# One product for all heads of the second attention's probabilities, the norm's floor on GpSimd, and a new order of the work

## The diff under test

The two halves' probabilities are held in one tile with two buffers, divided by one product of 1,024 columns with one reciprocal of 8 sums. The floor of the squared norm (`ssm`) goes from VectorE to GpSimd, right before the power that reads it. All lags, the places of all pieces within each engine's step, the first and last elements' pieces and the PSUM banks are set anew; waits that the new order implies or needs are dropped or added. The blocks below are those of the middle elements; the blocks for the first and last four change alike. The rest of the diff moves blocks without changing what they compute.

```diff
-        p1 = sb("p1", [P, 2, 4, P])
+        p1 = sb("p1", [P, 2, 2, 4, P])
-        sm1 = sb("sm1", [P, H1])
+        sm1 = sb("sm1", [P, 2, H1])
-        rs1_0, rs1_1 = psV[:, 320:324], psV[:, 324:328]
+        rs1 = psV[:, 320:328]
...
 # GpSimd
                 if live(t, "rn"):
                     k = t - LAG["rn"]
-                    pool.wait_ge(S["ssm"], signalled("ssm", k))
+                    pool.wait_ge(S["ss"], signalled("ss", k))
+                    nc.gpsimd.tensor_scalar(ssm[:, k % 2, :], ss[:, k % 2, :], 1e-24, None, ALU.max).then_inc(norm_floor, 1)
+                    pool.wait_ge(norm_floor, k + 1)
                     nc.gpsimd.tensor_tensor(rn[:, k % 2, :], ssm[:, k % 2, :], minus_half[:, 0:1], ALU.pow).then_inc(S["rn"], 1)
...
 # ScalarE (p1 alike, with half 1)
-                        last = nc.scalar.activation(p1[:, 0, c, :], PB["s1_0"][:, c * P:(c + 1) * P], ACT.Exp,
-                                                    bias=nmx1[:, k % 2, 0 + c:1 + c], accum_out=sm1[:, 0 + c:1 + c])
+                        last = nc.scalar.activation(p1[:, k % 2, 0, c, :], PB["s1_0"][:, c * P:(c + 1) * P], ACT.Exp,
+                                                    bias=nmx1[:, k % 2, 0 + c:1 + c], accum_out=sm1[:, k % 2, 0 + c:1 + c])
...
 # VectorE
-                if live(t, "ssm"):
-                    k = t - LAG["ssm"]
-                    ts(ssm[:, k % 2, :], ss[:, k % 2, :], 1e-24, None, ALU.max).then_inc(S["ssm"], 1)
-                    dve.wait_ge(S["p0"], signalled("p0", k))
-                    nc.vector.reciprocal(rs1_0[:, :], sm1[:, 0:4]).then_inc(S["rs1_0"], 1)
-                    dve.wait_ge(S["p1"], signalled("p1", k))
-                    nc.vector.reciprocal(rs1_1[:, :], sm1[:, 4:8]).then_inc(S["rs1_1"], 1)
-                    dve.wait_ge(S["rs1_0"], signalled("rs1_0", k))
-                    tt(p1[:, 0, :, :], p1[:, 0, :, :], bc(rs1_0[:, :], 2, P), ALU.mult).then_inc(S["pn0"], 1)
-                    dve.wait_ge(S["rs1_1"], signalled("rs1_1", k))
-                    tt(p1[:, 1, :, :], p1[:, 1, :, :], bc(rs1_1[:, :], 2, P), ALU.mult).then_inc(S["pn1"], 1)
+                    dve.wait_ge(S["p0"], signalled("p0", k))
+                    dve.wait_ge(S["p1"], signalled("p1", k))
+                    nc.vector.reciprocal(rs1[:, :], sm1[:, k % 2, :]).then_inc(S["rs1"], 1)
+                    dve.wait_ge(S["rs1"], signalled("rs1", k))
+                    tt(p1[:, k % 2, :, :, :], p1[:, k % 2, :, :, :], bc(rs1[:, :].rearrange("p (n c) -> p n c", n=2), 3, P), ALU.mult).then_inc(S["pn"], 1)
...
 # TensorE (pT0 alike, behind pT1, with half 0 and no wait for pn of its own)
-                    pe.wait_ge(S["pn1"], signalled("pn1", k))
+                    pe.wait_ge(S["pn"], signalled("pn", k))
+                    pe.wait_ge(S["vc"], signalled("vc", k))
                     for c in range(4):
-                        last = nc.tensor.transpose(PB["pT1"][:, c * P:(c + 1) * P], p1[:, 1, c, :], ident[:, :])
+                        last = nc.tensor.transpose(PB["pT1"][:, c * P:(c + 1) * P], p1[:, k % 2, 1, c, :], ident[:, :])
...
 # the lags of these pieces (all others are new too; LAG of a first piece, st_a, goes from 10 to 22)
-    "ssm": 15, "rn": 20, "p0": 14, "rs1_0": 16, "pn0": 16, "pT0": 15, "p1": 14, "rs1_1": 16, "pn1": 16, "pT1": 16,
+    "rn": 33, "p0": 26, "p1": 26, "rs1": 28, "pn": 28, "pT0": 27, "pT1": 27,
```

More of the change, by code:

```diff
@@ new lines, in step @@
+                if live(t, "bufc", LATE):
+                    k = t - LATE["bufc"]
+                    act.wait_ge(S["disp_mm"], signalled("disp_mm", k))
+                    nc.scalar.copy(bufT[:, :, (k % HELD) * CAP:(k % HELD + 1) * CAP], PB["disp_mm"][:, 0:ES].rearrange("p (e s) -> p e s", e=E)).then_inc(S["bufc"], 1)
+                if live(t, "p1", EARLY):
+                    k = t - EARLY["p1"]
+                    act.wait_ge(S["nmx"], signalled("nmx", k))
+                    for c in range(4):
+                        last = nc.scalar.activation(p1[:, k % 2, 1, c, :], PB["s1_1"][:, c * P:(c + 1) * P], ACT.Exp,
+                                                    bias=nmx1[:, k % 2, 4 + c:5 + c], accum_out=sm1[:, k % 2, 4 + c:5 + c])
+                    last.then_inc(S["p1"], 1)
@@ new lines, in step @@
+                if live(t, "e0h2c"):
+                    k = t - LAG["e0h2c"]
+                    nc.scalar.activation(hT[:, k % 2, 2, 0:160], PB["e0h2"][:, 0:160], ACT.Relu, bias=b1s[:, k, 2:3]).then_inc(S["e0h2c"], 1)
+                if live(t, "p1"):
+                    k = t - LAG["p1"]
+                    act.wait_ge(S["nmx"], signalled("nmx", k))
+                    for c in range(4):
+                        last = nc.scalar.activation(p1[:, k % 2, 1, c, :], PB["s1_1"][:, c * P:(c + 1) * P], ACT.Exp,
+                                                    bias=nmx1[:, k % 2, 4 + c:5 + c], accum_out=sm1[:, k % 2, 4 + c:5 + c])
+                    last.then_inc(S["p1"], 1)
@@ new lines, in step @@
+                if live(t, "p0", LATE):
+                    k = t - LATE["p0"]
+                    act.wait_ge(S["nmx"], signalled("nmx", k))
+                    for c in range(4):
+                        last = nc.scalar.activation(p1[:, k % 2, 0, c, :], PB["s1_0"][:, c * P:(c + 1) * P], ACT.Exp,
+                                                    bias=nmx1[:, k % 2, 0 + c:1 + c], accum_out=sm1[:, k % 2, 0 + c:1 + c])
+                    last.then_inc(S["p0"], 1)
+                if live(t, "p1", LATE):
+                    k = t - LATE["p1"]
+                    act.wait_ge(S["nmx"], signalled("nmx", k))
+                    for c in range(4):
+                        last = nc.scalar.activation(p1[:, k % 2, 1, c, :], PB["s1_1"][:, c * P:(c + 1) * P], ACT.Exp,
+                                                    bias=nmx1[:, k % 2, 4 + c:5 + c], accum_out=sm1[:, k % 2, 4 + c:5 + c])
+                    last.then_inc(S["p1"], 1)
@@ new lines, in step @@
+                if live(t, "p0"):
+                    k = t - LAG["p0"]
+                    act.wait_ge(S["nmx"], signalled("nmx", k))
+                    for c in range(4):
+                        last = nc.scalar.activation(p1[:, k % 2, 0, c, :], PB["s1_0"][:, c * P:(c + 1) * P], ACT.Exp,
+                                                    bias=nmx1[:, k % 2, 0 + c:1 + c], accum_out=sm1[:, k % 2, 0 + c:1 + c])
+                    last.then_inc(S["p0"], 1)
+                if live(t, "vc", EARLY):
+                    k = t - EARLY["vc"]
+                    act.wait_ge(S["v"], signalled("v", k))
+                    nc.scalar.copy(v1[:, k % 3, :], PB["v"][:, :]).then_inc(S["vc"], 1)
@@ new lines, in step @@
+                if live(t, "c2m"):
+                    k = t - LAG["c2m"]
+                    pe.wait_ge(S["c0ys"], signalled("c2ys", k))
+                    if k >= 2:
+                        pe.wait_ge(S["c0f"], signalled("c2f", k - 2))
+                    for c in range(4):
+                        last = mm(PB["c2m"][k % 2][:, (c // 2) * P:(c // 2 + 1) * P], combT[:, 2 * (8 + k) + c // 2, c % 2, :], ys[:, k % 2, c, :],
+                                  start=(c % 2 == 0), stop=(c % 2 == 1))
+                    last.then_inc(S["c0m"], 1)
@@ L1237, in step @@
                     last.then_inc(S["pv"], 1)
+                if live(t, "c2t"):
+                    k = t - LAG["c2t"]
+                    pe.wait_ge(S["e0h2c"], signalled("e3h2c", k + 1))
+                    if k >= 1:
+                        pe.wait_ge(S["e0h3c"], signalled("e3h3c", k + 1))
+                    for c in range(4):
+                        y = flat(yT[:, 0 + 2 * k + c // 2, :, :])
+                        last = nc.tensor.transpose(PB["c2t"][k % 2][0:HALF, c * P:(c + 1) * P], y[:, (c % 2) * HALF:(c % 2 + 1) * HALF], ident[:, :])
+                    last.then_inc(S["c0t"], 1)
                 if live(t, "ffn0"):
@@ new lines, in step @@
+                if live(t, "s1", EARLY):
+                    k = t - EARLY["s1"]
+                    pe.wait_ge(S["qTc"], signalled("qTc", k))
+                    if k == 0:
+                        pe.wait_ge(d_h, 16)
+                    for c in range(4):
+                        for n in range(2):
+                            r = slice(n * D1, (n + 1) * D1)
+                            mm(PB[f"s1_{n}"][:, c * P:(c + 1) * P], qT[r, k % 2, c, :], kT[r, k % KT_HELD, c, :], start=(c == 0), stop=False,
+                               skip_group_check=True)
+                    for n in range(2):
+                        r = slice(n * D1, (n + 1) * D1)
+                        last = mm(PB[f"s1_{n}"][:, :], ident_b[r, n * D1 + k:n * D1 + k + 1].broadcast_to([D1, P]), bc(mask_all[r, :], 1, 4),
+                                  start=False, stop=True, skip_group_check=True)
+                    last.then_inc(S["s1"], 1)
@@ L1344, in step @@
+                if live(t, "su_norm"):
+                    pe.wait_ge(S["su_sq"], signalled("su_sq", 0))
```

(226 more changed lines are left out.)

2587 lines of the change are left out of this document (1172 added, 1415 removed), and 52 rows, old and new, of tables (BANK, EARLY, LAG, LATE).

## The program it belongs to

```python
# second layer: the projection is normalised before the scores
def _l2norm(v, axis):
    return v / jnp.maximum(jnp.linalg.norm(v, axis=axis, keepdims=True), 1e-12)
proj = _l2norm(xf @ Wp.T + bp, axis=1)
logits = proj @ simn * scale
# third layer: cross attention, 8 heads of 64
sim = jnp.einsum('bhid,bhjd->bhij', q, k)
sim = jnp.where(media_mask[:, None, None, :], sim, neg_inf)
attn = jax.nn.softmax(sim, axis=-1)
out = jnp.einsum('bhij,bhjd->bhid', attn, v)
```

## The kernel as it stood

| What | Value |
|---|---|
| Median of 3 runs | 516.11 us (515.3 to 517.82) |
| The profiled execution's own time | 516.22 us |
| Its span in the profile | 512.8 us |
| TensorE matmul busy (PE) | 458.8 us, 89% |
| VectorE busy (DVE) | 432.0 us, 84% |
| ScalarE busy (ACT) | 405.2 us, 79% |
| GpSimd busy (POOL) | 351.2 us, 68% |
| Granted TensorE clock, mean | 0.983 of full speed |
| Chain that ended last, by engine | PE 55%, DVE 17%, ACT 15%, POOL 6%, issue 4% |

### Its profile

One profiled execution on the slowest core, in us unless ns is written; L12 is line 12 of the kernel. 1 busy time (PEld: TensorE's weight loads), 2 busy tenths in 40 slices (PEclk: granted clock), 3 DMA queues, 4 the chain that ended last, 5 costly groups with the idle time before them and its releaser, 6 DMA issues.

```text
span 512.8 us, 11754 instructions
## 1 busy us (share of the span) xinstructions
PE 458.8 (89%) x3750; PEld 380.2 (74%) x3750; DVE 432.0 (84%) x1370; ACT 405.2 (79%) x1482; POOL 351.2 (68%) x447
## 2 busy tenths in 40 slices
PE   2546887898998889999999999999999989999996
PEld 1335666666666767888888888888888867888996
DVE  5998898999999999999999999999999986552323
ACT  2233887888888889999999999999999888866452
POOL 5356887888888888888888888888888851121000
PEclk9995998999999999999999999999999999999999
DMA  7400010000011100111110111111131001125562
GB/s 203 110 1 3 5 42 7 6 6 7 7 47 47 49 7 2 47 48 47 47 53 8 48 48 47 48 48 47 47 89 43 2 1 53 53 62 169 178 167 62
DMA packets 37356, 25.79 MB, mean 50 GB/s; under 512 B 3600, under 2 KB 32944, under 8 KB 37168
## 3 DMA queue, kind: packets, MB, share of 16 engines
q1 hardware_dynamic: 36432, 23.19, 15.9%
q10 hardware_dynamic: 864, 1.87, 1.1%
HBM read 22.95 MB, written 2.10 MB: 49 GB/s over the span
## 4 chain that ended last, share of the span: by engine, by line
PE 55%; DVE 17%; ACT 15%; POOL 6%; issue 4%; DMA 1%; SPq 0%; DVEq 0%
PE psum L1352 5%; PE psum L1225 5%; PE psum L1260 4%; PE psum L1442 4%; POOL rstd L542 3%; PE psum L1242 2%; PE psum L1305 2%; ACT pT L999 2%; ACT pT L1024 2%; PE psum L1409 2%; PE psum L1304 2%; PE psum L1574 2%; DVE mv L2118 2%; ACT xn L965 2%; ACT p L871 1%
## 5 line engine op out<-in xcount | busy, mean ns | idle before, releaser
L485 POOL TENSOR_TENSOR prod_qk<-qkv 128x1024 f32<-128x1024 f32 x24 | 49.8, 2073 | 14.9 <-ACT qkv L787 14.9
L644 POOL TENSOR_TENSOR prod_qk<-qkv 128x1024 f32<-128x1024 f32 x24 | 50.0, 2081 | 0.0
L871 ACT ACTIVATE p<-psum,nmx 128x128 f32<-128x128 f32 x112 | 39.6, 365 | 5.9 <-DVE nmx L1993 4.4
L881 ACT ACTIVATE p<-psum,nmx 128x128 f32<-128x128 f32 x112 | 40.4, 399 | 0.0
L1768 DVE TENSOR_REDUCE psum<-prod_qk 128x128 f32<-128x1024 f32 x28 | 34.1, 1218 | 0.0
L515 POOL TENSOR_TENSOR prod_av<-e,qkv 128x512 f32<-128x512 f32 x28 | 31.0, 1108 | 1.7 <-ACT e L816 1.7
L542 POOL TENSOR_TENSOR rstd<-var,minus_half 128x4 f32<-128x4 f32 (+1 forms) x30 | 30.2, 1005 | 2.4
L1352 PEld LDWEIGHTS psum<-kT,qT 64*128 64x128 f32 x384 | 23.3, 187 | 9.1 <-ACT qT L748 9.1
L1993 DVE TENSOR_REDUCE nmx<-psum 128x8 f32<-128x1024 f32 x24 | 29.3, 1223 | 0.5
L1802 DVE TENSOR_REDUCE o<-prod_av 128x64 f32<-128x1024 f32 x24 | 29.0, 1209 | 0.7 <-POOL prod_av L572 0.7
L1902 DVE TENSOR_REDUCE psum<-prod_qk 128x128 f32<-128x1024 f32 x24 | 29.3, 1219 | 0.1
(11 more groups left out here) (456 smaller groups left out, 1772.5 us busy)
## 6 DMA issues: line engine op xcount, KB each, us to landing
w1s<-in_W SPq DMA_DIRECT2D x32, 256.0 KB, 2.8
w2s<-in_W SPq DMA_DIRECT2D x32, 256.0 KB, 3.2
ctx_ring<-in_ctxT SPq DMA_DIRECT2D x32, 64.0 KB, 1.8
out<-o_out SPq DMA_DIRECT2D x16, 128.0 KB, 1.8
x_all<-in_x SPq DMA_DIRECT2D x4, 448.0 KB, 4.5
pack_b<-in_pack_b ACTq DMA_DIRECT2D x1, 1025.0 KB, 6.7
pack_a<-in_pack_a ACTq DMA_DIRECT2D x1, 279.5 KB, 3.0
bufT<-in_biases ACTq DMA_DIRECT2D x1, 192.0 KB, 3.9
```

The lines of the kernel that those rows point to most:

```text
L485: nc.gpsimd.tensor_tensor(pqk, qv, kv, ALU.mult).then_inc(S["qkb"], 1)
L644: nc.gpsimd.tensor_tensor(pqk, qv, kv, ALU.mult).then_inc(S["qka"], 1)
L871: last = nc.scalar.activation(p1[:, 0, c, :], PB["s1_0"][:, c * P:(c + 1) * P], ACT.Exp, bias=nmx1[:, k % 2, 0 + c:1 + c], accum_out=sm1[: ...
L881: last = nc.scalar.activation(p1[:, 1, c, :], PB["s1_1"][:, c * P:(c + 1) * P], ACT.Exp, bias=nmx1[:, k % 2, 4 + c:5 + c], accum_out=sm1[: ...
```

## Expected

The prediction took the fullest engine as the bound: VectorE from 100 to 200 us, TensorE from 200 to 400 us. Only VectorE's saving before 200 us counted: 516.1 - 4.7 = 511.4 us, predicted as 511.5, range 505 to 519.

## Timing with the edit

The kernel now needs 0.79% more time.

The changed kernel takes 521.02 us (median of 4 runs, 518.61 to 522.5) against 515.7 us for the kernel before beside it. The ratio is 1.0079, with a 95% interval of 1.0041 to 1.0117: slower by 0.8% (the two medians alone are 5.3 us apart, 1.0%). The profiled execution took 521.5 us, with a span of 519.6 us against 512.8.

The account below looks back on a forecast made before the run.

Parts of the forecast that it names:

- The saving on VectorE: Three small operations fewer per element on VectorE, each saving a fixed cost of 0.144 us: 0.43 us per element.
- the 0.43 us counts only while VectorE leads: From about 55 to 200 us, some eleven elements with VectorE fullest: 11 x 0.43 = 4.7 us gained.
- From 200 us on TensorE absorbs the rest: From 200 us, with TensorE full, the rest of VectorE's saving, about 8 us, becomes slack and shortens nothing.
- The way to the other side: Full stretch: transposes wait for all eight heads, 0.4 us in each of 20 elements; near 519.5 us; slower had chance 0.23.
- The floor on GpSimd as free: GpSimd gains the small floor operation and has 12 to 14 us free in each 100.
- The first 50 us and the end as net zero: The first 50 us and the end depend on the new order alone; their net was taken as zero.

## Looking back

### Why the prediction was wrong

The forecast was 511.5 us with a range of 505 to 519, and faster as the likeliest; the kernel took 521.02 us, slower by 0.8%.

**The main cause.** The joint product of all eight heads makes TensorE's first transposes wait for one product of 1.22 us, where half the heads take 0.69. With the product and the reciprocal per half again, and all else as changed, the kernel took 515.33 us, level with the kernel before (515.13 beside it). So the joint product costs the changed kernel about 5.7 us by the medians (521.02 - 515.33) and 4.3 us by the ratios to the kernel before, whose intervals lie apart. While the pipeline fills (55 to 130 us) it costs mostly through the clock: behind five waits of 1.65 to 2.57 us TensorE was granted 1.2 instead of 2.4 GHz. In the turn that was measured, the transposes and products that follow took 1.06 us longer, in the chain from one element's scores to the next. Within the changed kernel elements followed each other by 13.6 us with such a drop and by 12.7 us in the one turn without. When TensorE only did the keys' product twice for seven elements, 0.9 us more of work ahead of the wait, the drops between 55 and 130 us were gone. The distance between elements fell from 13.4 us (52.5 to 119.5 in five elements) to 12.6 (52.0 to 114.9), with the joint product still in. At element 6 this run was as early as the one with halves, 127.9 us against 133.8. Its time was 518.33 us, a gain of 2.7 us by the medians and 1.5 by the ratios, whose intervals overlap; at the end it lost some 3 us again, to waits for expert weights and one more drop.

**The saving on VectorE, three times the floor's 0.144 us = 0.43 us per element, was right by the records' lengths and too large by the engine's time.** The records got 0.40 us shorter per element. But the records of neighbouring operations overlap, and VectorE's busy time from 200 to 400 us fell by 4.1 us in 15.5 elements, 0.26 us each. So even where VectorE leads, the term was mis-sized: eleven elements at 0.26 us would be some 2.9 us and not 4.7. From 125 to 200 us, though, VectorE's busy time fell by 2.3 us (73.1 to 70.8) and the elements came no closer: 12.5 us before, 12.6 after.

**The step that failed: "So the 0.43 us counts only while VectorE leads. From about 55 us ... to 200 us some eleven elements pass: 11 x 0.43 = 4.7 us."** It took the fullest engine for the bound. While the pipeline fills, elements follow each other by a chain through all engines: scores, maxima, exponentials, sums, product, transposes, values, next scores. VectorE's other work runs beside it. In that chain the joint product is longer by 0.54 us than the second half's alone (1.22 against 0.68 us), and the first half's transposes no longer run while the second half is being divided. A gain of 4.7 us was forecast for these eleven elements; the changed kernel was 4.2 us later at element 12.

The Trainium skill has both sides in "Perfetto Trace Analysis", section "Optimizing Scalar/DVE Operations": grouping into larger operations helps where the engine is saturated, and "If Scalar/Vector aren't saturated, but are causing bubbles on other engines, breaking up instructions may allow work to be completed sooner." The runs agree with the second: joint 521.02 us, in halves 515.33 us. None of them shows the first: from 125 to 200 us, with VectorE at 97% before, the elements came no closer.

**The clock was not in the sum at all.** It could have been, since the page before shows an 8 in the clock's seventh slice. There two elements are 15.0 us apart instead of 12.5, around a wait of 1.52 us for the second half's product, with a clock of 0.51 from 85.9 to 89.3 us. The Trainium skill, "TensorE: Matmul & The Clock Gate", section "HAM oscillation — how this bites in real kernels", describes a loop whose every turn waits long enough for the clock to be lowered again and thus starts slow. The trace agrees in four turns running of the changed kernel (waits of 1.85 to 2.57 us, each followed by a granted clock of 0.50), with a mean of 0.89 from 55 to 130 us against 1.00 with the product in halves.

**"From 200 us on TensorE absorbs the rest" was right.** From element 12 to 23 the elements follow each other by 12.87 us before and 12.86 us after. This needs the new order: with the joint product alone in the old order they were 13.15 us apart, and the whole took 528.26 us. The order worked out anew hides much of what the product costs, so in the full stretch it is not the cause of the slowdown but its remedy.

**The way to the other side named the right mechanism in the wrong place.** It had the transposes waiting for the product, 0.4 us per element in the full stretch, 519.5 us. There TensorE waited for it once, for 0.4 us. The waits came in the filling stretch, 1.5 to 2.6 us each. The sum for this way also took off the 4.7 us that VectorE was to gain; without them it is 524.1 us.

**The floor on GpSimd as free was right.** With it back on VectorE the kernel took 519.94 us, with an interval of the ratio of 1.0061 to 1.0117 against 1.0041 to 1.0117.

**The first 50 us and the end as net zero holds for the first 50 us (0.4 us) but not for the last elements.** From element 24 to 31 the new order needs 89.5 us against 86.6, and 89.7 also with the product in halves, so this is the order and not the product. With the halves, 2.0 us of it come back behind element 31 (64.2 us to the end against 66.2 before), and the new order had already gained 2.4 us at element 6 (127.9 against 130.3), where the kernel before had its drop: so it comes out level. The changed kernel does not get the 2.0 us back (66.2 us). Its TensorE waits 4.5 us behind element 31 against 2.9 with the halves, 0.73 us of them for the joint product and 0.97 us in two waits at the start of an expert's products, 0.35 us for weights and 0.62 us for VectorE. What in the order costs the 3 us, and why the weights come later, was not tried and stays open.

### What to carry to other kernels

Here the time that joined operations saved on the fullest engine did not shorten the run, because the pace was set by a chain through several engines, in which the joint operation delayed its first consumer. The busy shares did not tell the two apart (VectorE at 97%). So follow one turn of the chain, from an event of one element to the same event of the next, before a saving is counted. Take the saving from when the next operation starts and not from the record's length. While a pipeline fills, look at what TensorE's clock does behind each wait: a wait of 2.1 us here cost a further 1.06 us. A cheap test of that price is to repeat a product in front of the wait.

### What was not expected of the hardware

- More work on TensorE brought the elements closer together: seven repeated products of 0.9 us, placed ahead of waits, made element 6 start 5.9 us earlier (127.9 against 133.8 us).
- The length of a wait does not by itself say whether the lower clock follows. Between 55 and 150 us, in the traces of all six kernels, each wait of TensorE of 1.84 to 2.59 us was followed by a granted clock of 0.50. Of the waits between 1.5 and 1.8 us two were (1.52 and 1.65) and seven were not (1.55, 1.56 twice, 1.58, 1.63, 1.68 and 1.74). With the halves, one drop came behind three waits of 0.85, 0.16 and 0.40 us with work in between. The runs do not show what decides.
- The mean granted clock of a run says little of its time: with the keys' product done twice the profiled run had 0.965 over its span and took 518.2 us, and the changed kernel had 0.983 and took 521.5 us. The former had a clock of 0.70 over the first 50 us, where TensorE was busy for 24.8 us, and the latter 1.00; yet its first row maxima started at 52.0 us, not later than the latter's 52.5.
